# Sending the last eight token tiles only through their two chosen experts, by sorted slots, in an attention and mixture-of-experts layer

**Profiler page.** The page is one execution under the profiler, slowest core; times in us unless marked ns, Lnnn a source line. Parts: engine busy times, 40 slices in busy tenths (PEclk is TensorE's granted clock), DMA queues, the critical chain, the costliest instruction groups (busy, mean ns, idle before and its releaser), DMA issues. The chain is left out here.

```text
span 1475.1 us, 23598 instructions
## 1 busy us (share of the span) xinstructions
PE 1405.7 (95%) x8781; PEld 661.7 (45%) x8781; DVE 1194.1 (81%) x2192; ACT 1087.8 (74%) x1230; POOL 1068.0 (72%) x542
## 2 busy tenths in 40 slices
PE   6899999999999999999999999999999399899997
PEld 3433444444444444444444444444444356466664
DVE  6778888888888888888888888888878668756464
ACT  6777878888888888788888888887876345556564
POOL 2955898989898988989898989988710034555554
PEclk9999999999999999999999999999999689999999
DMA  1031303122221313031212213032021000000000
GB/s 41 1 72 22 73 15 72 36 56 43 46 58 30 72 22 72 15 72 40 54 44 44 61 26 73 22 72 72 15 84 39 1 1 1 1 9 7 0 7 8
DMA packets 29219, 55.35 MB, mean 38 GB/s; under 512 B 12984, under 2 KB 13760, under 8 KB 25536
## 3 DMA queue, kind: packets, MB, share of 16 engines
q0 software_dynamic: 4032, 29.36, 9.7%
q1 hardware_dynamic: 25088, 24.68, 7.2%
HBM read 23.50 MB, written 1.17 MB: 17 GB/s over the span
## 5 line engine op out<-in xcount | busy, mean ns | idle before, releaser
L778 DVE TENSOR_TENSOR probs<-score_pv_ps,shift 128x512 f32<-128x512 f32 x1024 | 665.2, 686 | 145.6 <-PE score_pv_ps L625 145.5
L733 ACT ACTIVATE probs<-probs,cb_all 128x1024 f32<-128x1024 f32 x512 | 585.5, 1146 | 153.0 <-DVE probs L778 150.3
L623 PE MATMUL score_pv_ps<-q_hi,kc_hi 128*128 128x512 f16 x1024 | 389.5, 380 | 1.7 <-DVE probs L778 0.9
L624 PE MATMUL score_pv_ps<-q_lo,kc_hi 128*128 128x512 f16 x1024 | 388.1, 379 | 0.0
L625 PE MATMUL score_pv_ps<-q_hi,kc_lo 128*128 128x512 f16 x1024 | 388.1, 379 | 0.0
L761 DVE CUSTOM_DVE_ANT_0 dif_abs<-max_ps,dif_abs 128x1024 f32<-128x1024 f32 x248 | 301.3, 1215 | 0.2 <-ACT dif_abs L696 0.2
L696 ACT ACTIVATE dif_abs<-max_ps 128x1024 f32<-128x1024 f32 x248 | 251.8, 1016 | 61.1 <-PE max_ps L581 57.0
L516 POOL TENSOR_TENSOR wdT_lo<-probs,wdT_hi 128x2048 f16<-128x2048 f32 x58 | 238.0, 4103 | 68.2 <-ACT wdT_hi L708 65.7
L898 POOL TENSOR_TENSOR a_lo<-a,a_hi 128x512 f16<-128x512 f32 x128 | 148.0, 1162 | 125.3 <-ACT a_hi L961 118.2
L516 POOL TENSOR_TENSOR wuT_lo<-probs,wuT_hi 128x2048 f16<-128x2048 f32 x57 | 233.9, 4103 | 4.8
L623 PEld LDWEIGHTS score_pv_ps<-q_hi,kc_hi 128*128 128x128 f16 x1024 | 99.6, 97 | 175.1 <-issue 45.8
(11 more groups left out here) (206 smaller groups left out, 1688.5 us busy)
## 6 DMA issues: line engine op xcount, KB each, us to landing
kc_scratch<-kc_scratch POOLq DMA_DIRECT2D x28, 1024.0 KB, 7.4
shift<-shift_rows SPq DMA_DIRECT2D x60, 256.0 KB, 3.8
kc_scratch<-L_ffn_W_down SPq DMA_DIRECT2D x2, 1024.0 KB, 5.4
x<-L_attn_query SPq DMA_DIRECT2D x4, 256.0 KB, 3.8
out<-x SPq DMA_DIRECT2D x4, 256.0 KB, 2.4
shift_rows<-negmax SPq DMA_DIRECT2D x60, 2.0 KB, 1.5
taps_all<-L_attn_conv_w SPq DMA_DIRECT2D x8, 3.0 KB, 2.3
w_raw<-L_attn_Wq SPq DMA_DIRECT2D x1, 64.0 KB
```

Of the source, the lines that this page charges most:

```text
L623: nc.tensor.matmul(dst, kc_hi[:, h % 3, ks], q_hi[:, qs], start=True, stop=False)
L624: nc.tensor.matmul(dst, kc_hi[:, h % 3, ks], q_lo[:, qs], start=False, stop=False)
L733: nc.scalar.activation(two, two, ACT.Exp, bias=cb_all[:, 0, h:h + 1], scale=1.0 / SQD).then_inc(exp_done, 1)
L778: nc.vector.tensor_tensor(probs[:, (h * NT + kt) % PRING, c, :], score_bank(h, s), shift[:, par, c, :], ALU.add).then_inc(sub_done, 1)
```

**Old kernel.**

| what | value |
|---|---|
| time, median of 3 runs | 1479.19 us (1477.02 to 1479.68) |
| the profiled execution | 1476.93 us, span 1475.1 us, mean granted clock 0.986 |
| PE busy | 1405.7 us, 95% of the span |
| DVE busy | 1194.1 us, 81% |
| ACT busy | 1087.8 us, 74% |
| POOL busy | 1068.0 us, 72% |

**Reference program.**

```python
def _L0_ffn_ref(x, gate_W, W_gate, W_up, W_down):      # x: (1, 2048, 128)
    xf = x.reshape(B * T, D)
    logits = xf @ gate_W.T                              # 8 experts
    pi = _sinkhorn(-logits)                             # 20 iterations
    _, top_idx = jax.lax.top_k(pi, TOP_K)               # TOP_K = 2
    g = jnp.einsum('nd,efd->enf', xf, W_gate)
    u = jnp.einsum('nd,efd->enf', xf, W_up)
    y = jnp.einsum('enf,edf->end', jax.nn.silu(g) * u, W_down)
    out = jnp.zeros_like(xf)
    for k in range(TOP_K):
        out = out + y[top_idx[:, k], n_ar] * pi[:, k:k + 1]
    return out.reshape(B, T, D)
x = x + _layernorm(_L0_attn_ref(_layernorm(x), ...))
x = x + _layernorm(_L0_ffn_ref(_layernorm(x), gate_W, W_gate, W_up, W_down))
```

**Modification.** The first two chunks stay dense. The last eight tiles (ST = 8, 1024 tokens, 2048 pairs of a token and an expert) are sorted by expert through DRAM. While the second chunk runs, TensorE counts the place of each pair with small matmuls (in the bank that otherwise takes outputs), VectorE turns the counts into places, and GpSimd writes the rows with 16 indirect DMAs. Each expert's rows are rounded up to slots of 256, so that 15 slots always suffice, and 15 are always computed, in 30 units: a unit is 12 matmuls of 256 columns with weights picked by a register, the elementwise work of 512 columns, and 12 matmuls of 128 columns for one output tile of 128 rows. ScalarE copies an output tile, scaled by the token's coefficient, ahead of the silu of the newest unit; VectorE makes the low halves, and GpSimd writes each output tile to its tokens' rows in DRAM by one indirect DMA. Behind the last tile the pairs are loaded back (1024 rows of two times 128 values, in two halves), added, normalised and stored. The loops over chunks are unrolled.

```diff
+DENSE = 2
+DT = 8
+ST = NT - DT
+SLOT = 2 * P
+NSLOT = (2 * ST * P + NX * (SLOT - 1)) // SLOT
+UNITS, RT = 2 * NSLOT, 2 * NSLOT
+GROUPS = [range(a, min(a + TPC, RT)) for a in range(0, RT, TPC)]
+ROW = E + 2
+NOWHERE = 1000000.0
+POS_AT = 1
+SCATTER_AT = [3 + i * 25 // (2 * ST) for i in range(2 * ST)]
+DOWN_LAG, OUTPUT_LAG = 4, 5
+ROWS_AT = (8, 12)
...
+            sp.wait_ge(fill_ready, 2)
+            sp.dma_start(slot_rows, fill[:, None, :].broadcast_to([P, RT, ROW])).then_inc(filled, 16)
...
+            sp.wait_ge(scattered, 16 * 2 * ST)
+            for i, group in enumerate(GROUPS):
+                sp.dma_start(xs[:, group.start:group.stop, :], slot_rows[:, group.start:group.stop, :]).then_inc(xs_in[i], 16)
+            store(DENSE - 1)
+            sp.wait_ge(ys_out, 16 * RT)
+            pairs = token_rows.rearrange("(p t k) d -> p t k d", t=ST, k=2)
+            for i, ts in enumerate(halves):
+                sp.dma_start(yt[:, ts, :, :], pairs[:, ts, :, :]).then_inc(yt_in[i], 16)
+            for i in range(2):
+                store_half(i)
...
+                nc.gpsimd.indirect_dma_start(sorted_rows, bass.IndirectOffsetOnAxis(place_i[:, k, t:t + 1], 0),
+                                             rows[:, k, t, :], None).then_inc(scattered, 16)
+            def scatter_outputs(n):
+                if n % TPC == 0:
+                    pool.wait_ge(xs_to_ready, n // TPC + 1)
+                pool.wait_ge(ys_ready, n + 1)
+                nc.gpsimd.indirect_dma_start(token_rows, bass.IndirectOffsetOnAxis(xs_to[:, n:n + 1], 0),
+                                             ys[:, n, :], None, bounds_check=2 * ST * P - 1, oob_is_err=False).then_inc(ys_out, 16)
...
-            with pool.Fori(1, NC) as c:
+                if n == 0:
+                    tables()
+            for c in range(1, DENSE):
                 for n in range(HID):
                     hidden_lo(c, n, False)
+                    if c == DENSE - 1:
+                        for i, at in enumerate(SCATTER_AT):
+                            if at == n:
+                                scatter_tokens(i)
+            for n in range(RT):
+                scatter_outputs(n)
...
+            def token_copies(k):
+                nc.scalar.activation(rows[:, k, :, 0:E], h2[:, NT - ST:NT, :], ACT.Copy).then_inc(rows_ready, 1)
...
+                if n in ROWS_AT:
+                    token_copies(ROWS_AT.index(n))
...
+            def high_columns(i):
+                w = slice(0, len(GROUPS[i]) * P)
+                if i >= 2:
+                    act.wait_ge(gu_done, DENSE * HID + 4 * (i - 1))
+                act.wait_ge(xT_done, i + 1)
+                nc.scalar.activation(xT_hi[:, i % 2, w], group_bank(i)[:, w], ACT.Copy).then_inc(xT_hi_ready, 1)
+            def unit_silu(u):
+                act.wait_ge(gu_done, DENSE * HID + u + 1)
+                nc.scalar.activation(sg[:, u % 3, :], unit_banks(u)[0][:, :], ACT.Silu, scale=1.0 / WSCALE).then_inc(sg_ready, 1)
+            def unit_hi(u):
+                act.wait_ge(y_done, DENSE * NX + (u - 8) // 2 * 2 + 2 if u >= 8 else DENSE * NX - 1 + u // 4)
+                act.wait_ge(a32_ready, DENSE * HID + u + 1)
+                nc.scalar.activation(unit_hidden(a_hi, u), a32[:, u % ARING, :], ACT.Copy).then_inc(a_hi_ready, 1)
+            def unit_output(k):
+                act.wait_ge(y_done, DENSE * NX + k + 1)
+                nc.scalar.activation(ys[:, k, :], output_bank(k)[:, 0:E], ACT.Copy, scale=xs[:, k, E + 1:E + 2]).then_inc(ys_ready, 1)
+            high_columns(0)
+            high_columns(1)
+            for u in range(UNITS):
+                if u:
+                    unit_hi(u - 1)
+                if u >= OUTPUT_LAG:
+                    unit_output(u - OUTPUT_LAG)
+                unit_silu(u)
+                if u % 4 == 0 and u and u // 4 + 1 < len(GROUPS):
+                    high_columns(u // 4 + 1)
+                if u == 5:
+                    norm_guess(DENSE - 1)
+            unit_hi(UNITS - 1)
+            for k in range(UNITS - OUTPUT_LAG, UNITS):
+                unit_output(k)
+            nc.scalar.preload_act_table_set("natural_log_exp_and_others")
+            act.wait_ge(fvar_ready, 1)
+            nc.scalar.activation(fnewt[:, :], fvar[:, :], ACT.Ln).then_inc(fact_step, 1)
+            act.wait_ge(fact_step, 1)
+            nc.scalar.activation(frstd[:, :], fnewt[:, :], ACT.Exp, scale=-0.5).then_inc(frstd0_ready, 1)
+            act.wait_ge(fshift_ready, 1)
+            for t in range(halves[1].start, halves[1].stop):
+                nc.scalar.activation(fin[:, t, :], fin[:, t, :], ACT.Identity, bias=fshift[:, t:t + 1],
+                                     scale=frstd[:, t:t + 1]).then_inc(fnorm_ready, 1)
...
+                    for k in range(2):
+                        link(nc.vector.tensor_scalar(rows[:, k, :, E + 1], plan[:, NT - ST:NT, k], 1.0 / (PLAN * WSCALE), None, ALU.mult))
+                    nc.vector.tensor_tensor(both[:, :, :], hots[:, 0, NT - ST:NT, :], hots[:, 1, NT - ST:NT, :], ALU.add).then_inc(both_ready, 1)
...
+            def positions():
+                dve.wait_ge(tables_ready, 6)
+                dve.wait_ge(position_done, 1)
+                link(nc.vector.tensor_reduce(counts[:, :], position_ps[:, ST * NX:2 * ST * NX].rearrange("p (t e) -> p e t", e=NX), axis=AX.X, op=ALU.add))
+                link(nc.vector.tensor_tensor(grid[:, :, :], counts[:, :, None].broadcast_to([P, NX, NX]),
+                                             thresholds[:, None, :].broadcast_to([P, NX, NX]), ALU.is_gt))
+                link(nc.vector.tensor_reduce(tiles[:, :], grid[:, :, :], axis=AX.X, op=ALU.add))
+                link(nc.vector.tensor_tensor(grid[:, :, :], earlier[:, :, :], tiles[:, None, :].broadcast_to([P, NX, NX]), ALU.mult))
+                link(nc.vector.tensor_reduce(base[:, :], grid[:, :, :], axis=AX.X, op=ALU.add))
+                link(nc.vector.scalar_tensor_tensor(position[:, :, :], base[:, None, :].broadcast_to([P, ST, NX]), float(SLOT),
+                                                    position_ps[:, 0:ST * NX].rearrange("p (t e) -> p t e", e=NX), ALU.mult, ALU.add))
+                for k in range(2):
+                    link(nc.vector.tensor_tensor(both[:, :, :], hots[:, k, NT - ST:NT, :], position[:, :, :], ALU.mult))
+                    link(nc.vector.tensor_reduce(place[:, k, :], both[:, :, :], axis=AX.X, op=ALU.add))
+                nc.vector.tensor_copy(place_i[:, :, :], place[:, :, :]).then_inc(place_ready, 1)
+                link(nc.vector.tensor_tensor(slot_grid[:, :, :], slots[:, :, None].broadcast_to([P, NSLOT, NX]),
+                                             base[:, None, :].broadcast_to([P, NSLOT, NX]), ALU.is_ge))
+                link(nc.vector.tensor_reduce(slot_expert[:, :], slot_grid[:, :, 1:NX], axis=AX.X, op=ALU.add))
+                nc.vector.tensor_scalar(slot_weights[:, :], slot_expert[:, :], float(FT), None, ALU.mult).then_inc(slot_weights_ready, 1)
...
+                    if n == POS_AT and c == DENSE - 1:
+                        positions()
...
+            def low_columns(i):
+                group = GROUPS[i]
+                w = slice(0, len(group) * P)
+                dve.wait_ge(xT_hi_ready, i + 1)
+                nc.vector.tensor_tensor(xT_lo[:, i % 2, w], group_bank(i)[:, w], xT_hi[:, i % 2, w], ALU.subtract).then_inc(xT_ready, 1)
+                dve.wait_ge(xs_in[i], 16)
+                nc.vector.tensor_copy(xs_to[:, group.start:group.stop], xs[:, group.start:group.stop, E]).then_inc(xs_to_ready, 1)
+            def unit_product(u):
+                dve.wait_ge(a_lo_ready, DENSE * HID + u - ARING + 1)
+                dve.wait_ge(sg_ready, DENSE * HID + u + 1)
+                nc.vector.scalar_tensor_tensor(a32[:, u % ARING, :], sg[:, u % 3, :], 1.0 / WSCALE, unit_banks(u)[1][:, :],
+                                               ALU.mult, ALU.mult).then_inc(a32_ready, 1)
+            def unit_lo(u):
+                dve.wait_ge(a_hi_ready, DENSE * HID + u + 1)
+                nc.vector.tensor_tensor(unit_hidden(a_lo, u), a32[:, u % ARING, :], unit_hidden(a_hi, u), ALU.subtract).then_inc(a_lo_ready, 1)
+            weigh(DENSE - 1, NX - 2, False)
+            low_columns(0)
+            low_columns(1)
+            weigh(DENSE - 1, NX - 1, False)
+            for u in range(UNITS):
+                unit_product(u)
+                if u:
+                    unit_lo(u - 1)
+                if u % 4 == 0 and u and u // 4 + 1 < len(GROUPS):
+                    low_columns(u // 4 + 1)
+                if u == 2:
+                    output_statistics(DENSE - 1)
+                if u == 8:
+                    normalise(DENSE - 1)
+            unit_lo(UNITS - 1)
+            steps = [0]
+            def flink(ins):
+                steps[0] += 1
+                ins.then_inc(fin_step, 1)
+                dve.wait_ge(fin_step, steps[0])
+            for i, ts in enumerate(halves):
```

(172 more changed lines are left out.)

68 lines of the change are left out of this document (47 added, 21 removed).

**Outcome.** Faster: a run takes 1.8% less time than it did.

| | before | after |
|---|---|---|
| time, median of 4 | 1478.93 us | 1452.33 us |
| ratio, 95% interval | | 0.982 (0.9803 to 0.9837) |
| span of the profiled execution | 1475.1 us | 1448.9 us |

The kernel is 26.6 us faster. Three stretches share the change of the spans, 26.2 us. They meet at the last gate and up matmul of the second chunk and at the last down matmul.

The account below looks back on a forecast made before the run. The prediction took TensorE to bound the dense chunks and the units. It summed 1479 - 67 (units) + 13 (end) + 8 (places) + 4 (change of form) = 1437 us, and predicted 1438 us, range 1422 to 1458 us.

Parts of the forecast that it names:

- the pace of a unit: Last two chunks: 30 units at 2.05 to 2.2 us, 62 to 66 us in all, so 65 to 69 us less.
- 131 us for two dense chunks: Kernel before, first weighing of second chunk to that of fourth: 131 us, 65.5 us a chunk, 2.05 us a step.
- the places: Second chunk: small vector steps TensorE waits for, and 16 indirect writes beside 32 low halves on GpSimd; 8 us more.
- the end: Behind the last output tile: 4 us for the indirect write, 5 for the load, 4 for doubled vector work; 13 us more.
- the change of form: Between dense steps and units: transposing and splitting the sorted rows, plus the copies beside Sinkhorn; 4 us more.
- Twice as many matmuls, and addresses from a register: In each unit: more matmul issues and register-addressed weights, allowed for in the estimate of 2.05 to 2.2 us.
- The strongest rival, slow indirect writes: GpSimd over 4 us per indirect write: second chunk held up 40 us, units near 4.5 us, about 1520 us; slower at 0.04.

**Why the direction was right and the time 14 us too low.**

**Main cause.** The kernel is faster, 1452.33 against 1478.93 us, because 30 units do the work of 64 dense steps. With 8 of the 30 units left out, which held only filler, the kernel took 1431.36 us, 2.6 us less for each. The stretch from the last gate and up matmul of the second chunk to the last down matmul (the product with W_down) shrank from 136.7 to 90.3 us. It would have shrunk by some 11 us more with one instruction of ScalarE ahead of a wait and not behind it.

**The term that was mis-sized: the pace of a unit.** The forecast was 1438 us, with 30 units at 2.05 to 2.2 us, 62 to 66 us in all, on the ground that TensorE would go on to be the limit, as ScalarE has only 1.5 us of work in each. From the first gate matmul to the last down matmul the units took 83.6 us (1345.5 to 1429.1), and the last 20 of them followed each other at 2.57 us. The amounts of work were right; their order was not looked at. ScalarE does, for each unit, the high half of the unit before, then an output copy, then silu, so that it waits for a product before it may copy, and the next down matmuls wait for that copy since there is one output bank. In the chain that ended last the ring down, gate and up, silu, product, high half, copy closes once in two units, every 5.1 to 5.4 us. With the copy moved ahead of the high half, and nothing else, the kernel took 1440.86 us, 11.5 us less, and the last 20 units followed each other at 2.04 us.

Even so the units took 72.2 us (1347.2 to 1419.4), 6 us above the upper end of the forecast. Most of it lies in the first ten units, where three times silu follows silu only after 2.9, 4.4 and 4.6 us. The changed kernel has the same gaps (2.9, 4.4 and 4.3 us). Beside them stand the statistics and the norm of the second chunk, which both kernels do there, with two table loads of 1.28 us on ScalarE around its share of them. ScalarE, then VectorE of the changed kernel:

```profile
1358.80 1.28 ACT L1101 ACT_TABLE_LOAD   x1
...
1361.33 1.28 ACT L1139 ACT_TABLE_LOAD   x1
1362.62 0.60 ACT L1139 ACTIVATE sg<-ebank 128x512 f32<-128x512 f32 x1
```

```profile
1371.04 1.12 DVE L1350 TENSOR_SCALAR mix<-mix,mmean,mrstd 128x128 f32<-128x128 f32 x4
1372.19 0.69 DVE L1354 TENSOR_TENSOR x<-x,mix 128x512 f32<-128x512 f32 x1
1372.80 0.68 DVE L1423 SCALAR_TENSOR_TENSOR a<-sg,ebank 128x512 f32<-128x512 f32 x1
```

No run took this work away.

**The sum, term by term.** The forecast added 1479 - 67 + 13 + 8 + 4 = 1437 us. Its 131 us for two dense chunks run from the first operation of the second chunk's weighing to the fourth operation of the fourth chunk's; from first to first it is 130.1 us (1287.7 to 1417.8), a slip of 1 us. To the last down matmul the two dense chunks took 133.8 us (1332.2 to 1466.0), 2.7 of them for the last group of down matmuls of the second chunk, which stays: 131.1 us. The units cost 83.6 us in place of 64, 19.6 more; the places cost 0.5 more, the end 2.3 and the change of form 1.9 less (below). 1437 + 19.6 + 0.5 - 2.3 - 1.9 = 1452.9 us, against 1452.33 measured. That the kernel with the copy moved comes within 3 us of the 1438 forecast is in part luck: its units are still 8 us above the 64 of the sum, and the end and the change of form make up for 4 of them.

The wait for the copy can't simply be dropped, as the next products would be written over an output tile that isn't copied yet. Nor would two halves of one bank have served: the Trainium skill says in "PSUM — Partial Sum Buffer", section "PSUM bank collisions raise a hardware error", that two engines on the same bank and the same 32 partitions at once are an error, whatever the addresses. No run here shows a collision. The same page of the Trainium skill, section "Engine vs sequencer instructions", calls ScalarE's queue strictly first in, first out; the trace agrees, the copy starting at 1394.78 us only behind the high half of 1394.25 although its output tile had been complete since 1393.4.

**Twice as many matmuls, and addresses from a register.** The forecast allowed up to 0.15 us a unit for both. With the copy moved the addresses cost nothing: weights picked by constants, so that rows meet the wrong experts at the same work, gave 1441.76 us there, against 1440.86 with registers. In the changed kernel the same edit gave 5.3 us (1447.01 us): a group of 12 down matmuls that had waited issued in 0.94 us with registers and in 0.66 with constants. So, by these times, near half of what the ring cost (5.3 of 11.5 us) was this slow issue behind the wait, and it goes when the wait goes. The number of matmuls cost next to nothing: twelve of 256 columns issued in 1.31 us (1393.45 to 1394.76, copy moved), six of 512 before in 1.30 us (1328.26 to 1329.56).

**The places and the indirect writes in the second chunk: 8 us forecast, about 8.5 measured.** Silu of the second chunk's second step, ahead of the places, starts 1.0 us later than before (1270.97 against 1269.99), of its third 5.9 us (1277.20 against 1271.29), of its last 9.5 us (1339.22 against 1329.76). VectorE shows why the most of it comes at once; its timeline in the changed kernel:

```profile
1272.01 0.68 DVE L1298 SCALAR_TENSOR_TENSOR a<-sg,ebank 128x512 f32<-128x512 f32 x1
1274.71 0.22 DVE L1378 TENSOR_REDUCE counts<-ebank 128x8 f32<-128x64 f32 x1 [2.02 <-PE ebank L1573]
...
1277.97 0.17 DVE L1393 TENSOR_SCALAR slot_weights<-slot_expert 128x15 int32<-128x15 f32 x1
1278.06 0.68 DVE L1298 SCALAR_TENSOR_TENSOR a<-sg,ebank 128x512 f32<-128x512 f32 x1
```

From the end of one product at 1272.69 (1272.01 + 0.68) to the start of the next at 1278.06 are 5.4 us: 2.0 of waiting for the counts, then 14 small steps. The other 3.6 us come behind it, 2.9 of them between silus near 1287 and 1304 us, beside the statistics and the norm of the first chunk and the first indirect writes; what share the writes have in them wasn't tried.

**The strongest rival, slow indirect writes,** put at over 4 us each, which would have set a pace of 4.5 us a unit, fails: one holds GpSimd for 0.98 us, and between them GpSimd waits for ScalarE's copies (35.9 us in all, 21 times). The 1520 us forecast for it left out the 13 and 4 us of the sum; with them it would have been near 1540.

**Behind the last tile: 13 us forecast, 10.7 measured.** The chain that ended last, after:

```profile
1431.96 2.09 DMA token_rows<-att_buf,xs_to
1434.05 0.02 issue
1434.07 3.92 DMA y_late<-token_rows
1437.99 0.02 issue
1438.01 0.70 DVE fin L1456
1438.74 0.87 DVE fst L1458 x4
```

The last three indirect writes stand in GpSimd's queue, 1.29 us apart:

```profile
1429.38 0.98 POOL L1020 DMA_INDIRECT token_rows<-att_buf,xs_to  x1 [0.30 <-issue]
1430.67 0.98 POOL L1020 DMA_INDIRECT token_rows<-att_buf,xs_to  x1 [0.30 <-issue]
1431.96 0.98 POOL L1020 DMA_INDIRECT token_rows<-att_buf,xs_to  x1 [0.30 <-issue]
```

The last one lands 2.1 us behind its start. The load starts 5.0 us behind the last down matmul (1429.1 to 1434.07), where 4 were allowed for the write; 2.2 of them pass from the end of the last output copy (1429.75) to the start of its write, while GpSimd works off the two before. The first half of the load takes 3.9 us, and the second isn't waited for; 5 were allowed, from the 7.4 us of a transfer of 1024 KB. From the first sum to the end of the last addition it is 7.9 us (1438.01 to 1445.93), where the same stretch before took 6.1 (1466.22 to 1472.28): 1.9 us more, where 4 were allowed.

**The change of form, 4 us forecast, about 2 measured.** The first gate matmul of the units starts 6.7 us after the last matmul of gate and up in the second chunk (1338.8 to 1345.5 us), with two groups of 48 down matmuls, 2.7 us each, and the first eight transposes (1.0 us) in between. Before, it was 2.9 us (1329.34 to 1332.24) with one such group; the other lay in the third chunk. So the change of form adds 1.1 us there, and with the 1.0 us by which the second chunk was late ahead of the places 2.1. It wasn't tried alone.

**To carry to other kernels.**

Where engines work in a pipeline, adding up each engine's work per step isn't enough: write down the order of each queue and follow every wait around until it closes; the length of the ring over the steps it spans is a pace of its own (5.1 to 5.4 us over two units here, 2.6 us each, against 2.0 us of TensorE's streaming). An operation that frees a buffer belongs ahead of one in the same queue that has to wait for another engine. A cure can bring a wait of its own: with a second output bank, shared with the transposes, and silu ahead of the high half the kernel took 1446.13 us, 5 us more than with the copy moved alone. A busy share of 93% doesn't show that TensorE is at its peak: compare the number of instructions in the stretch, here 298 against 351.

**What the runs showed of the hardware.**

A VectorE operation on 128x4 elements can take as long as GpSimd's work beside it. VectorE's timeline in the second chunk of the changed kernel:

```profile
1297.29 2.90 DVE L1345 TENSOR_TENSOR mnewt<-mrstd 128x4 f32<-128x4 f32 x1
1300.23 0.16 DVE L1346 TENSOR_TENSOR mnewt<-mnewt,mvar 128x4 f32<-128x4 f32 x1
```

and GpSimd's beside it:

```profile
1297.89 2.28 POOL L987 TENSOR_TENSOR a_lo<-a,a_hi 128x512 f16<-128x512 f32 x2
```

The first ends at 1300.19 us (1297.29 + 2.90), as GpSimd's two low halves do at 1300.17 (1297.89 + 2.28); the next, of the same size, takes 0.16 us. Before, the same operation took 0.62 us in the same place (1289.37 us). The Trainium skill, "SBUF — State Buffer", section "SBUF: two separate sides", describes a pair of ports that VectorE and GpSimd share and that the one that starts first holds for a whole instruction. The trace agrees with the waiting, without proving it, as no run took GpSimd's work away. It leaves the order open: VectorE's operation starts 0.6 us ahead of the two low halves, beside an indirect write that held GpSimd from 1296.88 to 1297.86 us.
